# A recommendation tower: ScalarE fetches one feature for three chunks instead of two, and TensorE puts its gram blocks and turns side by side

## The diff under test

ACT fetches feature 26 for three chunks (6, 10, 14) into two buffers that are used in turn, and issues 5 or 6 rows in a group, 32 in a chunk, where it issued 22. SyncE still fetches nine chunks, now 3, 4, 7, 8, 9, 11, 12, 13 and 15, so that 12 chunks have feature 26 fetched and 4 have it gathered. In the groups with gram blocks PE's order was block, two features, turn, block, two features; it becomes block, turn, block, four features. The last chunk is written out in full, with the same work in another order; the second layer of the chunk before comes after the third of the last quads, and the four features that fill in between quads follow quads 3 to 6.

```diff
--- before.py
+++ after.py
@@ -48,16 +48,17 @@
 DW = NF + SHIFTS
 AHEAD = 6
 FETCHED = NF - 1
-FETCH_CHUNKS = (3, 4, 6, 7, 9, 10, 12, 13, 15)
+FETCH_CHUNKS = (3, 4, 7, 8, 9, 11, 12, 13, 15)
 FETCH_BUFFERS = 3
 FETCHES = len(FETCH_CHUNKS)
-ACT_CHUNKS = (8, 14)
+ACT_CHUNKS = (6, 10, 14)
 IDS_AT_ONCE = 32
 ROW_BYTES = 4 * P
 IDS_BY_ACT = 16
-ROWS_IN_GROUP = (3, 3, 3, 4, 5, 0, 4)
-LAST_FILL = {2: 18, 3: 19, 5: 20, 6: 21}
-LAST_GROUPS = {1: 1, 3: 2, 6: 3}
+ACT_BUFFERS = 2
+ROWS_IN_GROUP = (5, 5, 5, 5, 6, 0, 6)
+LAST_FILL = {3: 18, 4: 19, 5: 20, 6: 21}
+LAST_GROUPS = {0: 1, 3: 2, 5: 3}
 STAGE = 4
 
 
@@ -107,7 +108,7 @@
         ident = sb("ident", [P, P])
         fetched = sb("fetched_rows", [P, FETCH_BUFFERS, P])
         fetch_ids = sb("fetch_ids", [FETCHES + len(ACT_CHUNKS), P], t["ids"].dtype)
-        fetched_by_act = sb("fetched_by_act", [P, len(ACT_CHUNKS), P])
+        fetched_by_act = sb("fetched_by_act", [P, ACT_BUFFERS, P])
         idx = [sb(f"idx{i}", [P, NF], t["ids"].dtype) for i in range(2)]
         y = sb("y", [P, NC])
         yt = arena[0:NC, AW:AW + P]
@@ -273,7 +274,7 @@
                 elif by_act(c, f):
                     n = ACT_CHUNKS.index(c)
                     pe.wait_ge(rows_by_act[n], 16 * P)
-                    source = fetched_by_act[:, n, :]
+                    source = fetched_by_act[:, n % ACT_BUFFERS, :]
                 else:
                     slot, _ = slot_of(par, f)
                     pe.wait_ge(gathered[slot], 16 * gathers_of_slot(slot, c, f))
@@ -423,22 +424,16 @@
                     if g < QUADS // 2:
                         grams(pm, pp, 2 * g)
                     ahead = (m, par, g + 1) if g + 1 < NG else (m, 1, 0) if par == 0 else (m + 1, 0, 0)
-                    part = len(fs) - 2
-                    if g >= QUADS // 2:
-                        fc1(m, par, fs[:1], first)
-                        turn_group(*ahead)
-                        fc1(m, par, fs[1:part], first)
-                    else:
-                        fc1(m, par, fs[:part], first)
-                    if g == 6:
-                        fc1_pairs(pm, pp, c - 1)
-                    if g < QUADS // 2:
-                        turn_group(*ahead)
+                    lead = 1 if g >= QUADS // 2 else 0
+                    fc1(m, par, fs[:lead], first)
+                    turn_group(*ahead)
                     if g < QUADS // 2:
                         grams(pm, pp, 2 * g + 1)
                     if g == 1 and not first:
                         fc2(c - 2)
-                    fc1(m, par, fs[part:], first)
+                    if g == 6:
+                        fc1_pairs(pm, pp, c - 1)
+                    fc1(m, par, fs[lead:], first)
                     if g == 5:
                         turn_pairs(pm, pp, c - 1)
 
@@ -460,28 +455,37 @@
 
                 m, c = NC // 2 - 1, NC - 1
                 turn_h1(c - 2)
-                for q in range(QUADS):
-                    grams(m, 0, q)
-                    fc1(m, 1, [q])
-                    if q in LAST_GROUPS:
-                        turn_group(m, 1, LAST_GROUPS[q])
-                    if q == 2:
-                        fc2(c - 2)
-                fc1(m, 1, [8, 9])
+                grams(m, 0, 0)
+                turn_group(m, 1, 1)
+                grams(m, 0, 1)
+                fc1(m, 1, [0, 1, 2])
+                grams(m, 0, 2)
+                fc2(c - 2)
+                grams(m, 0, 3)
+                fc1(m, 1, [3, 4])
+                turn_group(m, 1, 2)
+                grams(m, 0, 4)
+                fc1(m, 1, [5])
+                grams(m, 0, 5)
+                fc1(m, 1, [6, 7])
+                turn_group(m, 1, 3)
+                grams(m, 0, 6)
+                fc1(m, 1, [8])
+                grams(m, 0, 7)
+                fc1(m, 1, [9, 10])
                 turn_group(m, 1, 4)
-                fc1(m, 1, [10, 11, 12])
+                fc1(m, 1, [11, 12, 13])
                 turn_pairs(m, 0, c - 1)
-                fc1(m, 1, [13, 14, 15])
+                fc1(m, 1, [14, 15, 16])
                 turn_group(m, 1, 5)
                 fc1_pairs(m, 0, c - 1)
                 turn_group(m, 1, 6)
-                fc1(m, 1, [16])
+                fc1(m, 1, [17])
                 turn_h1(c - 1)
-                fc1(m, 1, [17])
                 pe.wait_ge(x_low, NC * NG)
                 for q in range(QUADS):
                     grams(m, 1, q, last_gram)
-                    if q == 1:
+                    if q == 2:
                         fc2(c - 1)
                     if q in LAST_FILL:
                         fc1(m, 1, [LAST_FILL[q]])
@@ -504,6 +508,8 @@
 
                 table = t[f"tbl_{FETCHED}"].rearrange("v d -> (v d)").bitcast(U8)
                 for n in range(len(ACT_CHUNKS)):
+                    if n >= ACT_BUFFERS:
+                        act.wait_ge(x_turned, (ACT_CHUNKS[n - ACT_BUFFERS] + 1) * NF)
                     for r in range(P):
                         if r % IDS_BY_ACT == 0:
                             if n == 0 and r == 0:
@@ -512,7 +518,7 @@
                                 fetch_ids[FETCHES + n:FETCHES + n + 1, r:r + IDS_BY_ACT], engines=[mybir.EngineType.Activation],
                                 min_val=0, max_val=(t[f"tbl_{FETCHED}"].shape[0] - 1) * ROW_BYTES,
                                 skip_runtime_bounds_check_because="ids are row numbers of their tables")
-                        act.dma_start(fetched_by_act[r:r + 1, n, :].bitcast(U8),
+                        act.dma_start(fetched_by_act[r:r + 1, n % ACT_BUFFERS, :].bitcast(U8),
                                       table[bass.ds(offsets[r % IDS_BY_ACT], ROW_BYTES)].rearrange("(o b) -> o b", o=1)
                                       ).then_inc(rows_by_act[n], 16)
                         yield
```

## What the kernel has to compute

```python
e = jnp.stack([tbl_0[ids[:, 0]], ..., tbl_26[ids[:, 26]]], axis=1)      # 2048 x 27 x 128, float32
interactions = jnp.einsum('bfd,bgd->bfg', e, e)                         # 27 x 27 for each sample
z = jnp.concatenate([e.reshape(B, -1), interactions[:, TRIU_I, TRIU_J]], axis=1)
h = jnp.concatenate([z, dense_ctx], axis=1)                             # 2048 x 3823
h = jnp.maximum(h @ W_top1 + b_top1, 0.0)                               # 512
h = jnp.maximum(h @ W_top2 + b_top2, 0.0)                               # 256
y = h @ W_top3                                                          # 1
```

## The kernel as it stood

| | before |
|---|---|
| median of three runs | 557.6 us |
| profiled execution | 557.84 us |
| its span | 556.0 us |
| PE busy, share of the span | 516.8 us, 93% |
| Pool busy, gathers | 397.7 us, 72%, 421 gathers |
| DVE busy | 304.7 us, 55% |
| ACT busy | 262.8 us, 47% |
| rows issued by SyncE, by ACT | 1152, 256 |

### Profiler output for the unedited kernel

One profiled execution on the slowest core, in us unless ns is written; L12 is line 12 of the kernel. 1 busy time (PEld: TensorE's weight loads), 2 busy tenths in 40 slices (PEclk: granted clock), 3 DMA queues, 4 the chain that ended last, 5 costly groups with the idle time before them and its releaser, 6 DMA issues.

```text
span 556.0 us, 11628 instructions
## 1 busy us (share of the span) xinstructions
PE 516.8 (93%) x2691; PEld 483.9 (87%) x2691; DVE 304.7 (55%) x802; ACT 262.8 (47%) x763; POOL 397.7 (72%) x425
## 2 busy tenths in 40 slices
PE   1769999899999999999999999989999999999997
PEld 0668989799898989899899999979989898999895
DVE  4776536445454654546455454645545374555765
ACT  5885534343453534444344444434444353444562
POOL 6777777777777777777777777777777777777700
PEclk9998999999999999999999999999999999999999
DMA  6884222222222222222222222222222222222100
GB/s 189 248 261 123 56 59 56 54 57 54 59 55 59 56 55 57 55 57 55 58 58 54 58 54 56 56 56 58 55 58 54 56 56 55 57 57 55 53 12 1
DMA packets 28622, 38.07 MB, mean 68 GB/s; under 512 B 15681, under 2 KB 18001, under 8 KB 28561
## 3 DMA queue, kind: packets, MB, share of 16 engines
q0 software_dynamic: 13472, 27.62, 18.8%
q1 hardware_dynamic: 9488, 9.32, 5.8%
q10 hardware_dynamic: 5600, 0.46, 0.7%
HBM read 37.35 MB, written 0.01 MB: 67 GB/s over the span
## 4 chain that ended last, share of the span: by engine, by line
PE 67%; DMA 11%; issue 7%; DVE 4%; ACT 4%; POOL 3%; ACTq 3%; SPq 0%; POOLq 0%; DVEq 0%
PE gram L313 8%; DMA rows<-in_tbl_dram,idx 8%; PE acc L298 8%; PE acc_x_turned L298 7%; PE acc_x_turned L283 7%; PE acc L299 6%; PE acc L300 6%; PE acc_x_turned L299 6%; PE acc_x_turned L300 6%; POOL rows L254 3%; DMA arena<-in_w_dram 3%; DVE arena L700 2%; ACTq L515 2%; ACT x_split L535 1%; PE misc L358 1%
## 5 line engine op out<-in xcount | busy, mean ns | idle before, releaser
L254 POOL DMA_INDIRECT rows<-in_tbl_dram,idx x421 | 397.5, 944 | 131.6 <-issue 109.8
L556 ACT ACTIVATE arena<-gram 32x108 f32<-32x108 f32 x504 | 126.6, 251 | 71.9 <-PE gram L313 57.9
L689 DVE TENSOR_TENSOR arena<-gram,arena 32x108 f32<-32x108 f32 x504 | 133.3, 264 | 29.9 <-ACT arena L556 24.2
L667 DVE TENSOR_TENSOR x_split<-acc_x_turned,x_split 128x512 fp32r<-128x512 f32 (+1 forms) x112 | 75.2, 672 | 129.2 <-ACT x_split L535 129.1
L535 ACT CAST x_split<-acc_x_turned 128x512 fp32r<-128x512 f32 (+1 forms) x112 | 63.9, 570 | 122.7 <-PE acc_x_turned L283 102.2
L298 PE MATMUL acc_x_turned<-w_high,x_split 128*128 128x512 f32 x216 | 99.4, 460 | 2.5 <-DVE x_split L667 2.5
L283 PE MATMUL acc_x_turned<-ident,rows 128*128 128x128 f32 x421 | 73.0, 280 | 30.5 <-DMA rows<-in_tbl_dram,idx 17.8
L298 PE MATMUL acc<-w_high,x_split 128*128 128x512 f32 x216 | 98.6, 456 | 2.1 <-DVE x_split L667 1.9
L283 PEld LDWEIGHTS acc_x_turned<-ident,rows 128*128 128x128 f32 x421 | 54.1, 141 | 48.5 <-issue 21.2
L299 PE MATMUL acc_x_turned<-w_low,x_split 128*128 128x512 f32 x216 | 87.1, 403 | 0.0
L300 PE MATMUL acc_x_turned<-w_high,x_split 128*128 128x512 f32 x216 | 86.6, 401 | 0.0
(11 more groups left out here) (94 smaller groups left out, 377.1 us busy)
## 6 DMA issues: line engine op xcount, KB each, us to landing
fetched_rows<-in_tbl_dram SPq DMA_DIRECT2D x1152, 0.5 KB
arena<-in_w_dram SPq DMA_DIRECT2D x27, 256.0 KB, 3.8
rows<-in_tbl_dram,idx POOLq DMA_INDIRECT x421
fetched_by_act<-in_tbl_dram ACTq DMA_DIRECT2D x256, 0.5 KB
packed<-in_dense_ctx_dram ACTq DMA_DIRECT2D x64, 2.0 KB
arena<-in_w_tail_dram SPq DMA_DIRECT2D x2, 256.0 KB, 3.3
arena<-in_W_top_dram SPq DMA_DIRECT2D x2, 256.0 KB, 4.4
arena<-in_w_tail_dram SPq DMA_DIRECT2D x1, 224.0 KB
```

Of the source, the lines that this page charges most:

```text
L254: nc.gpsimd.indirect_dma_start(rows[:, slot, :], None, t[f"tbl_{f}"], bass.IndirectOffsetOnAxis(ap=idx[par][:, f:f + 1], axis=0),).then_in ...
L556: nc.scalar.mul(d, banks[q % len(banks)][a:a + FP, :, 0, a:a + NF].rearrange("p t g -> p g t"), 0.5).then_inc(gram_half, 1)
L667: nc.vector.tensor_tensor(xs[par][:, 1, :, a:a + n], xt[:, 0:n, :].rearrange("p f s -> p s f"), xs[par][:, 0, :, a:a + n].bitcast(F32), AL ...
L689: ins = nc.vector.tensor_tensor(d, banks[q % len(banks)][a:a + FP, :, 1, a:a + NF].rearrange("p t g -> p g t"), d, ALU.add)
```

## Forecast, written ahead of the run

The prediction took Pool's gather queue, not PE, to bound the loop. From 557.6 us it took 1.25 for one gather less and 0.6 in the last chunk, giving 555.75, stated as 555.7 us, range 554.6 to 557.2.

## On the chip

Change in run time: -0.23%.

| | before | after |
|---|---|---|
| median in 22 runs of each | 558.37 us | 556.96 us |
| lowest to highest | 556.97 to 559.72 | 556.02 to 558.29 |
| ratio (95% interval) | | 0.9977 (0.9970 to 0.9984) |
| span of the profiled execution | 556.0 us | 554.9 us |
| gathers by Pool | 421 | 420 |

The change is faster by 0.23% (0.16% to 0.30%), which is 1.3 us of 558.37.

A forecast was written before the change was run, and what follows sets the result against it.

The forecast's parts named there:

- What bounds the loop: Main loop: Pool's queue of row gathers, 1.25 us apart without a hole, sets the pace, not PE.
- The joined pieces on PE: Groups with grams: joins save restarts, up to 0.7 us of PE time a chunk, which only becomes longer waiting for rows.
- ACT's fuller queue: ACT issues 32 rows a chunk instead of 22; PE waits some 0.4 us in group 4, absorbed by waits for rows.
- the strongest way to slower: ACT's queue delays x_low by 1.38 us in all 13 chunks, giving about 562 us; slower by over 0.2% had chance 0.07.
- 0.6 us in the last chunk: One more feature ahead of group 4's awaited turn brings the last grams 0.7 to 0.9 us sooner, less x_low wait.
- the last `x_low`: Last chunk: a wait of 0.2 to 0.3 us, now two instructions nearer, taken off the gain there.
- the gather's 1.25: Pool's queue: fetched chunks go from 11 to 12, so Pool issues one gather less, saving 1.25 us.

## Review

### Why the prediction was right about the loop and wrong about the last chunk

**The main cause.** The gain is the one gather that Pool no longer issues. Pool starts a gather every 1.249 us with no hole from 49 us to the last one, before and after the change. With 421 gathers the stretch behind the hole lasted 479.54 us, with 420 it lasted 478.28. The new fetching alone gave a ratio of 0.9980, all of the change 0.9977, and the new order of PE alone 1.0002. With two more gathers left out the kernel took 554.48 us, another 2.5 us less. So one gather is worth its period in the queue, within what the runs resolve.

**What bounds the loop.** The prediction said that Pool's queue does, though its busy share is only 72% and PE's is 93%. It read this from the spacing of the gathers. That was right: the ratios just given follow the number of gathers and not the order of PE's work.

**The joined pieces on PE.** They were said to be worth up to 0.7 us of PE time in a chunk, and nothing in the total. The second half was right: with the old fetching the new order took 558.08 us against 558.00, and the waits of PE's queue of weight loads for rows grew from 14.3 to 18.6 us. The size was too large: where Pool was relieved of 36 gathers, a group with a join took 4.35 us instead of 4.43, so 0.3 us a chunk. The price had been taken from a lone piece of three matmuls, 0.89 us against 0.71 in a run; a join takes away only one start of a run, in which the second matmul follows after 0.34 us instead of 0.24. Where Pool was relieved, the new order was still worth some 6 us, in good part because it also took away 6.8 us of waits for `x_low`, which the prediction had not seen in it.

**ACT's fuller queue.** Since ACT issues ten rows more in a chunk, a wait of 0.4 us for `x_low` was expected in each. Between 90 and 528 us PE waited 1.6 us for it altogether, in seven places; with the new fetching and the old order it waited 4.8 us in nine, about 0.5 each. So the size fits the old order of PE, and the new order removes most of it. Neither shows in the time (556.87 us with the old order, 556.96 with the new one); PE waits for rows as well. The danger named as the strongest way to slower, 1.38 us in every chunk, did not come: the loads of offsets had moved to groups 0 and 3, and the longest such wait was 0.5 us.

**The step that failed: 0.6 us in the last chunk.** The prediction took the wait of 0.90 us for a row of group 4, saw one feature moved ahead of it, and counted that feature as saved, less 0.2 to 0.3 us of waiting for the last `x_low`. The feature was moved, and the wait fell to 0.32 us. What it left out is the chain of the pairs. The new order also puts nine features instead of seven ahead of the last gram block of the first half. That block came at 519.61 us against 519.48 before, although Pool's last gather came 1.22 us earlier, so DVE finished packing the pairs at 525.40 against 525.54. Before, PE turned them 0.5 us after that; now it had to wait 0.50 us for them. From the awaited row to the turn of the pairs it is 3.04 us instead of 2.40, which uses up most of the 0.7 us that the moved feature was worth. The wait for the last `x_low` came about as foreseen: the last gram blocks start 0.05 us after it is ready, where before they came 0.6 us after.

From the awaited row to the last gram blocks the kernel before took 9.89 us and the kernel after 10.06. The kernel after with the old last chunk put back took 9.87. Two more runs with the new last chunk, one with the old fetching and one with two gathers fewer, took 10.05 and 10.06, with waits of 0.56 and 0.55 us for the packing. Behind the last gram blocks the new order gains about as much: from Pool's last gather to the end of the span it is 27.45, 27.41 and 27.46 us in the three traces with the old last chunk, and 27.57, 27.30 and 27.47 us in these three with the new one. So the term is 0.6 us on paper and nothing on the chip.

One thing stays open. ACT's four loads of dense features, which follow the turn of the pairs, held its queue for 3.25 us in the kernel after instead of 1.73, and the split of group 5 began 0.7 us after its turn instead of at once. In the other two runs they took 2.88 and 2.82 us and PE was not held up behind them, yet the stretch was as long. So they don't explain the loss. Why they took longer no run isolates.

**The sum.** A gain of 1.85 us was forecast, and the ratio makes it 1.3 us: the gather's 1.25 is there, the 0.6 is not. The predicted time, 555.7 us, lies 1.26 us under the measured median of 556.96. Of that 0.77 us is the base: three runs had given 557.6 us for the kernel before, 22 runs gave 558.37. The other 0.5 us is what the difference of the medians, 1.41 us, falls short of the forecast 1.9, about the failed term.

**The queue, not the transfers.** Gathers follow each other at 1.249 us all through the loop, while from 100 to 500 us the 16 DMA engines are 22% busy. This agrees with the Trainium skill, "Perfetto Trace Analysis", section "What 'DMA-bound' means": a kernel can be bound on the sequencer of the engine that issues its DMAs, whose track is then solid with DMA windows, and these are the generation of descriptors and not the moving of data. Here Pool's windows fill 0.94 us of each 1.249, and the rest of it, 0.30 us, is issue.

### What to carry to other kernels

Look at the spacing of an engine's instructions and not only at its busy share. A queue that repeats 0.94 us of work and 0.30 us of issue without a hole is full, though its busy share is 76% in that stretch and 72% of the span. Here the new order of PE's pieces won nothing as long as that queue was full. Time saved on TensorE turned into a longer wait there, but it was kept in store, and some 6 us came out as soon as Pool was relieved. In a tail, moving work ahead of a known wait gains only if what else is moved keeps its consumers on time; follow the chain behind it, here gram block, packing, turn of the pairs, before counting it.

### What the runs showed of the hardware

- The period of the gathers differed between executions: 1.2488 us in the kernels before and after (479.54 us for 384, 478.28 for 383), 1.2506 to 1.2508 in three others (480.22 for 384, 479.03 for 383, 476.57 for 381). Over the loop this is 0.7 us, half of what the change gave. The idle time at the hole near 49 us varied from 0.39 to 3.17 us. So the span of a single profile can't weigh a change of this size, and the count of gathers in a stretch without holes can.
- A weight load took 0.14 us before a turn, 0.19 before a gram block and 0.30 before an `fc1` matmul, all of 128 columns (kernel before):

```profile
L283 PEld LDWEIGHTS acc_x_turned<-ident,rows 128*128 128x128 f32 x421 | 54.1, 141 | 48.5 <-issue 21.2
L313 PEld LDWEIGHTS gram<-x_split 128*128 128x128 f32 x504 | 71.4, 189 | 2.5 <-DVE arena L689 0.2
L298 PEld LDWEIGHTS acc<-w_high,x_split 128*128 128x128 f32 x216 | 65.8, 305 | 3.7 <-DVE x_split L667 3.3
```

  The Trainium skill, "TensorE: Matmul & The Clock Gate", section "LDWEIGHTS (loading the stationary operand)", puts it in ns at the number of columns over 1.2, from which 107 ns is an estimate. The trace differs, and from one kind of load to the next; the measurement decides.
- With Pool relieved and the new order, the longest wait of PE in the loop was one for SyncE's row by row fetching, 3.68 us for the rows of chunk 13. Behind it TensorE's clock fell:

```profile
455.07 0.33 PE L289 MATMUL acc_x_turned<-ident,fetched_rows 128*128 128x128 f32 x1 [3.68 <-DMA fetched_rows<-in_tbl_dram]
...
457.10 0.63 PE L304 MATMUL acc<-w_high,x_split 128*128 128x512 f32 x1
457.52 0.63 PE L305 MATMUL acc<-w_low,x_split 128*128 128x512 f32 x1
```

  PE had run 0.38 us in the 4 us before 455. The granted clock was 1.00 until then, 0.50 from 457.0 to 459.5, which is the lower of its two levels (1.2 GHz), and 0.96 from 459.5 to 462. A matmul of 512 columns took 0.63 us in that stretch instead of 0.40. From 456.26 to 459.79 PE did what takes 2.15 us elsewhere (239.98 to 242.13 in the kernel before), so the fall cost about 1.4 us.
